# Background matmuls of a vision transformer: two of them in every second group of score units

## What was changed

A part of "embed", "value", "project" and "expert" has two tiles in place of one, and a part of "query" and "key" is a whole chunk in place of half of one. `groups_of` keeps the number of groups that a piece took, and `lay` spreads the parts over it, so that they stand in every second group. "turn" had two tiles in a part already, one part a group, and keeps that.

```diff
 def parts_of(kind, g):
+    return 1 if kind in ("query", "key", "route", "gate") else -(-GROUPS[g][1] // 2)
+
+
+def groups_of(kind, g):
+
     n = GROUPS[g][1]
     return {"turn": -(-n // 2), "query": 2, "key": 2, "route": 1, "gate": 1}.get(kind, n)
...
         for i in range(first, last):
-            for part in range(parts_of(*pieces[i])):
-                at.setdefault(head, {})[group] = i, part
-                group += 1
+            parts, room = parts_of(*pieces[i]), groups_of(*pieces[i])
+            for part in range(parts):
+                at.setdefault(head, {})[group + room // parts * part] = i, part
+            group += room
...
             def tiles(kind, g, part):
 
                 t, n = 4 * g, GROUPS[g][1]
-                return range(t + 2 * part, t + min(2 * part + 2, n)) if kind == "turn" else range(t + part, t + part + 1)
+                return range(t + 2 * part, t + min(2 * part + 2, n))
...
                     side = A_KINDS.index(kind) - 3
                     s, w = CHUNKS[g]
-                    w0 = w // 4 * 2
-                    x, y = (0, w0) if part == 0 else (w0, w)
-                    last = nc.tensor.matmul(bank[:, x:y], WQK[:, side, :], XNT[:, s + x:s + y], start=True, stop=True)
+                    last = nc.tensor.matmul(bank[:, 0:w], WQK[:, side, :], XNT[:, s:s + w], start=True, stop=True)
```

## The program it belongs to

```python
h = _L0_tok_ref(x, L0_tok_W, L0_tok_b, L0_tok_cls)          # patches @ W.T + b, class token ahead
h = jnp.concatenate([jnp.broadcast_to(cls_tok, ...), h], axis=1)
h = h + _L0_attn_ref(_layernorm(h, axis=-1), ...)           # query, key, value; softmax(q k^T * SCALE) v; projection
h = h + _L0_ffn_ref(_layernorm(h, axis=-1), ...)            # gate * (x @ We[idx] + be[idx]), idx by the mean over tokens
...
attn = jnp.einsum('bhqd,bhkd->bhqk', q, k) * SCALE
attn = jax.nn.softmax(attn, axis=-1)
out = jnp.einsum('bhqk,bhkd->bhqd', attn, v)
```

## The kernel as it stood

| | |
|---|---|
| time, median of 3 runs | 4988.77 us (4979.54 to 4989.52) |
| profiled execution: time, span | 4990.11 us, 4988.3 us |
| PE busy (TensorE matmuls) | 4708.4 us (94%) |
| ACT busy (ScalarE) | 4629.5 us (93%) |
| DVE busy (VectorE) | 1181.5 us (24%) |
| chain of work that ended last | PE 73%; ACT 17%; issue 5%; DVE 3% |
| exponentials, L621 | 4992 instructions, 4623.1 us busy |
| scores, L1035, and values, L1058 | 1939.0 us and 2480.8 us busy |

### One profiled run, no edit

The page is one execution under the profiler, slowest core; times in us unless marked ns, Lnnn a source line. Parts: engine busy times, 40 slices in busy tenths (PEclk is TensorE's granted clock), DMA queues, the critical chain, the costliest instruction groups (busy, mean ns, idle before and its releaser), DMA issues.

```text
span 4988.3 us, 120613 instructions
## 1 busy us (share of the span) xinstructions
PE 4708.4 (94%) x42756; PEld 2367.7 (47%) x42756; DVE 1181.5 (24%) x2985; ACT 4629.5 (93%) x5018; POOL 60.4 (1%) x76
## 2 busy tenths in 40 slices
PE   3899999999999999999999999999999999999994
PEld 3444445444445444444444444444444544444442
DVE  7113102332023310234111430124202332000114
ACT  0899999999999999999999999999999999999992
POOL 0000000000000000000000000000000000000000
PEclk7899999999999999999999999999999999999996
DMA  4323322432334332442333332342332541333212
GB/s 140 61 61 84 65 45 49 102 95 41 64 59 106 80 51 45 85 105 56 61 56 96 80 70 48 65 102 76 60 63 42 116 88 28 64 56 75 37 30 69
DMA packets 133232, 346.37 MB, mean 69 GB/s; under 512 B 22093, under 2 KB 94232, under 8 KB 119320
## 3 DMA queue, kind: packets, MB, share of 16 engines
q1 hardware_dynamic: 132656, 338.44, 32.9%
HBM read 219.67 MB, written 118.68 MB: 68 GB/s over the span
## 4 chain that ended last, share of the span: by engine, by line
PE 73%; ACT 17%; issue 5%; DVE 3%; DMA 1%; ACTq 1%; SPq 0%; DVEq 0%
PE PO L1058 35%; PE S L1035 29%; ACT E L621 17%; PE PO L964 2%; PE PO L987 2%; PE PO L957 1%; PE PO L992 1%; PE PO L952 1%; PE PO L955 1%; PE PO L990 1%; DVE QB L746 0%; ACTq L619 0%; DVE PARTS L761 0%; DVE QSH L755 0%; DVE QB L756 0%
## 5 line engine op out<-in xcount | busy, mean ns | idle before, releaser
L621 ACT ACTIVATE E<-S 128x1008 f32<-128x1008 f32 x4992 | 4623.1, 1030 | 253.9 <-PE S L1035 207.7
L1058 PE MATMUL PO<-E,VX 128*32 128x393 f32 (+4 forms) x27136 | 2480.8, 483 | 11.0 <-issue 6.8
L1035 PE MATMUL S<-QA,KA 50*128 50x504 f32 (+30 forms) x13120 | 1939.0, 390 | 132.3 <-ACT E L621 82.1
L1035 PEld LDWEIGHTS S<-QA,KA 50*128 50x128 f32 x13120 | 1209.2, 184 | 1310.4 <-ACT E L621 1074.2
L1058 PEld LDWEIGHTS PO<-E,VX 128*32 128x32 f32 x27136 | 800.5, 109 | 978.8 <-issue 541.4
L861 DVE COPY OB<-PO 128x393 f32<-128x393 f32 x128 | 72.6, 567 | 980.3 <-PE PO L1058 974.3
L964 PE MATMUL PO<-XNT,WQK 128*128 128x224 f32 x448 | 149.9, 425 | 31.4 <-DVE QB L746 30.8
L707 DVE COPY H<-PO 128x512 f32<-128x512 f32 (+1 forms) x56 | 35.5, 634 | 513.8 <-PE PO L952 513.4
L854 DVE SCALAR_TENSOR_TENSOR VRES<-PO,gcol,VRES 128x512 f32<-128x512 f32 (+1 forms) x56 | 38.7, 693 | 463.3 <-PE PO L992 462.9
L732 DVE TENSOR_TENSOR VRES<-PO,BV 128x512 f32<-128x512 f32 (+1 forms) x56 | 35.4, 634 | 469.9 <-PE PO L957 469.9
L822 DVE TENSOR_TENSOR VRES<-PO,H 128x512 f32<-128x512 f32 (+1 forms) x56 | 35.4, 633 | 461.0 <-PE PO L987 460.8
(11 more groups left out here) (80 smaller groups left out, 1145.3 us busy)
## 6 DMA issues: line engine op xcount, KB each, us to landing
QA<-qk_scratch SPq DMA_DIRECT2D x384, 196.1 KB
KA<-qk_scratch SPq DMA_DIRECT2D x384, 196.1 KB
qk_scratch<-PARTS SPq DMA_DIRECT2D x96, 448.0 KB, 2.6
o_scratch<-OB SPq DMA_DIRECT2D x128, 196.5 KB, 2.2
v_scratch<-VRES SPq DMA_DIRECT2D x32, 400.0 KB, 2.4
VH<-v_scratch SPq DMA_DIRECT2D x64, 200.0 KB, 3.1
DX<-r_scratch SPq DMA_DIRECT2D x48, 196.5 KB
XN<-o_scratch SPq DMA_DIRECT2D x48, 196.5 KB
```

Source lines behind the costliest of these rows:

```text
L621: nc.scalar.activation(E[:, at:at + UW].rearrange("p (n w) -> p n w", w=BW), S[u % SLOTS][:, :, 0:BW], ACT.Exp, scale=SCALE).then_inc(prob ...
L1035: last = nc.tensor.matmul(S[u % SLOTS][0:r, n, at:at + w], KA[par][rows_, kt * P:kt * P + r].bitcast(F32R), QA[par][rows_, q0:q0 + w].bitc ...
L1058: last = nc.tensor.matmul(PO[half][32 * j:32 * j + 32, to:to + c1 - c0], VX[par][0:r, kt, :], E[0:r, c0 % EW:c0 % EW + c1 - c0], start=kt ...
```

## Timing with the edit

Run time went up by 1.9%.

The kernel takes 5081.55 us (median of 4 runs, 5078.22 to 5087.03) where the kernel before takes 4989.15 us beside it: ratio 1.0189, 95% interval 1.0171 to 1.0207. It is slower by about 92 us. The profiled execution has a span of 5085.3 us.

A forecast was written before the change was run, and what follows sets the result against it. TensorE was taken to set the pace with background, ScalarE without. Chunks saving 20 us and tile pairs 34 us, less parts where ScalarE paces, made about 50 us: 4937 us, range 4885 to 4985.

The forecast's parts named there:

- What bounds the kernel: ScalarE paces groups without background, 2.69 us each; TensorE paces those with background, 2.86 us each.
- The saving for each interruption: In TensorE's background parts, each interruption costs 0.21 us; merging saves 0.2 us per chunk, 0.1 us per pair of tiles.
- the three slots level a full group against a short one: At the score slots, TensorE gains about 0.25 us in the short group and its early scores wait, so savings go through.
- The way to the other side: Slots do not level: a pair of groups takes 5.97 us, not 5.72; 434 pairs give 5090 us; slower had chance 0.14.
- The lone stretches outside the stream gain next to nothing: Background work standing alone outside the stream was expected to save next to nothing from the change.

## Afterwards

### Why the prediction was wrong

The forecast was 4937 us, 50 us faster; measured were 5081.55, 92 us slower.

**The main cause.** The doubled parts cost time because TensorE waits for a free score slot right ahead of them and ScalarE runs dry behind them. In each group TensorE writes three units of scores into three slots, then does the part of background, then the values; the third unit has to wait until ScalarE has emptied its slot. Moving the double part ahead of the third score unit of its group, with the same parts in the same groups, took the time from 5081.55 to 4963.65 us, and TensorE's waits for exponentials from 163.8 to 68.4 us. Where the doubled parts run, the change loses 51.4 us at the tiles and 16.8 us at the chunks against before; with them ahead of the third unit the same groups gain 36.5 and 10.8. Of the 92 us that the change costs, 68 are lost in these groups, and a further 24.5 where an image begins, for a reason of its own (below).

**What bounds the kernel: right.** In stretches with background TensorE set the pace before the change; without background ScalarE did, and there nothing moved (73.50 us busy of 73.50, before and after).

**The saving for each interruption: right in kind, and for the tiles even larger.** It was put at 0.2 us for a chunk made whole and 0.1 us for two tiles together. A whole chunk holds TensorE for 0.95 us where two halves took 1.16. Two tiles of the projection hold it for 0.65 us (2235.23 to 2235.88 of the trace after) where two single ones took 0.84, so 0.19.

**That the three slots level a full group against a short one: the step that failed.** The prediction let TensorE gain 0.25 us on the exponentials in the short group and keep it, with the scores waiting in their slots. It counted slots and not the order of the work. The third unit of a group needs the slot of the unit three back, so TensorE can't pass it before that exponential has ended, however early it comes. The lead of the short group is lost at the third unit of the full one, right ahead of its part (0.21 us idle ahead of the unit at 2213.38 in the trace of the change). When TensorE may go on, ScalarE has three units left, work until 2216.04, 2.66 us, and in that time TensorE must write the third unit (0.43 us), do the double part (0.95) and the values (1.48), together 2.86, and then write the next score unit. It is late, and ScalarE is idle for 0.74 us until 2216.78. More lead than the slots hold can't be stored; each full group pays for most of its own part, and each short one lasts as long as its exponentials. The lengths show it: the short group lasts 2.69 us in the change and the full one with a chunk 3.58 in the pair shown, so 6.27 in place of 6.0; over all images a pair of groups with tiles lasts 5.91 us in place of 5.76, one with chunks 6.18 in place of 6.01.

**The way to the other side: named, with nearly the right price.** The prediction told what would happen without levelling, a short group of 2.69 us and a full one with all of its part, and gave 5090 us; it gave slower a chance of 0.14. That the price came out near is luck, as two errors offset each other: the full groups lost less (68 us, not over 100), and a loss not thought of came on top.

**The code ahead of the loop: not thought of.** "The lone stretches outside the stream gain next to nothing" was right for their own time, but their length moves the loop. Ahead of the loop the change has 56 instructions fewer in the trace, as the first image's chunks are whole there too, and at the start of each further image TensorE then stops a second time, for 2.28 us in the case shown, after which its granted clock is 0.50 in one stretch of 5 us. Over seven boundaries this is 24.5 us. With those 56 instructions put back ahead of the loop, and the loop as in the change, the second stop is gone and the time falls from 5081.55 to 5051.62 us. Of the six kernels compared, the three with the short code ahead of the loop (the change, the change with its double part moved, and whole chunks with single tiles) have the second stop at all seven boundaries. The three with the old length (before, the change with those instructions back, and paired tiles with half chunks) have it at none. That an instruction block ends just behind the loop's first instructions is inferred from the 16,384-byte packets beside the stops; the addresses themselves were not seen.

### What to carry to other kernels

Two engines that pace each other over a ring of buffers level uneven work only as far as the ring lets one run ahead, and what counts is where in the program the wait for a free buffer stands: put a lump of side work ahead of that wait and part of it runs in time that was lost; put it behind and most of its length is paid. Here a whole chunk is 0.95 us of work, and the full group was on average 0.52 us longer than the short one with the chunk ahead of the wait, and 0.80 us with it behind. Fewer and larger interruptions do save TensorE's overhead, but ask first whether the engine behind has enough work stored to outlast the lump.

Compare the start of each loop iteration in both traces when code ahead of a loop changes length, even if that code takes no time worth naming.

### What the runs showed of the hardware that was not expected

At the jump back to the start of the loop over the images TensorE stops for 2.1 to 2.8 us, at all seven boundaries of all six kernels compared (2.43 us in the change at the boundary shown), beside a packet of 16,384 bytes of the instruction queue. In the three kernels with the shorter code ahead of the loop it stops once more, for 1.7 to 2.7 us (2.28 us there), after six of the group's eight score matmuls; that it waits there for the next packet is inferred. The Trainium skill, page "Runtime: NRT & Kernel Launch", section "Instruction fetch mechanics", states that instructions are refilled in blocks of 16 KiB and that a taken branch to a target that is not at hand makes the engine wait for its page; the packets of 16,384 bytes at 1348.46 and 1352.18 us agree in their size and lie beside both stops.

The stops cost more than their own length. Behind the two of the change the granted clock was 0.50 for one stretch of 5 us and 0.67 in the next, and one set of values took 2.84 us in place of 1.53. Behind the one stop of the kernel before one set took 2.70 us, but the low grant was shorter: 0.72 in its stretch and 0.94 in the next.
